# A new order in the head, a moved high copy and paired channel sums in an eight-core NNMF convolution block

## The chip, the cores and the metric

The kernel runs as one program on the eight NeuronCores of one Trainium2 chip; each core takes one image of the batch. The metric is device time in microseconds of the slowest core. Three runs of the kernel before gave 947.35 to 949.05 us, median 947.76 us.

## The reference, cut to what matters

One layer on x of shape (8, 96, 56, 56), float32:

```python
xn = relu(layernorm over channels of x, with ln1_w, ln1_b)
# nnmf_conv2d: 3x3 kernels, padding 1, 4 groups of 24 channels, 25 iterations
w = abs(weight) / (sum of abs(weight) over its axes 1, 2, 3)
xn = xn / (xn.sum(channels) + 1e-12)
h = full(1 / 96)
for _ in range(25):
    recon = conv_transpose2d(h, w)
    h = h * conv2d(xn / (recon + 1e-12), w)
    h = h / (h.sum(channels) + 1e-12)
x = x + h
out = x + (gelu(layernorm(x) @ w1 + b1) @ w2 + b2)      # per pixel, 96 -> 384 -> 96
```

## The kernel before, in words

**Layout.** A core's 56 image rows are spread over four quadrants of 32 partitions by row modulo 4 (24 channels used in each); along the free axis lie the 4 channel groups, 14 or 15 row slots and 56 columns. The slots are cut in two strips, A (slots 0 to 7) and B (the rest), so there are eight planes, (strip, group), of 448, 392 or 336 columns, and eight PSUM banks, one for each plane. Sums over channels and the layer norm's mean and variance use the banks of groups 2 and 3 of their strip.

**Engines.** Every engine has its own instruction stream, written out by hand, with semaphores between them. What is computed in an iteration of the loop, plane by plane:

- PE: the transposed convolution `recon` of h. h is held as a high and a low half in float16, in two copies: `h_even` and `h_odd`, the same rows moved by two quadrants. `transposed_high` takes six pairs of matmuls for a plane, `transposed_low` three; of each pair one works on 64 output columns of the array with `h_odd`, the other on the other 64 with `h_even` (line 415). Likewise `conv` (line 454) with `r_even` and `r_odd`, in float32, which is two passes for each matmul. `channel_sum` (lines 461, 463) multiplies by a 128 x 128 matrix of -1 in blocks, with the partial sum `usum` first and the last plane second.
- ScalarE (ACT): the reciprocal's seed by Ln and Exp (`recon_seed`, lines 630 and 636), the high half of h (`high_part`, line 656), the shifted ratio of strip B (`copy_ratio`), the seed of the channel sum (lines 580, 583), and for planes A 0 and A 3 the shifted high half.
- DVE: a Newton step on the seed (line 863), the ratio (869), h times conv (877), the channel sum's inverse (884, 887), the normalisation of h (890) and, for the other planes, the shifted copies of the high half: `shift_down` (896) and `shift_up` (900), which together let PE start `transposed_high` of that plane.
- POOL: x times seed (351), partial channel sums (359, 362) and the low half of h (`low_part`, 367).
- SP: DMAs that shift the ratio of strip A and the low halves of both strips.

PE's order in an iteration is: channel sum of B, A's planes (high 0, 1, low 0, high 2, low 1, high 3, low 2, low 3), B's planes, conv B 0, conv A 0 to 3, channel sum of A, conv B 1 to 3.

**The head.** Before the loop x is loaded plane by plane (A from SP's queue, B from ACT's, behind the weights). PE sums the planes for the mean (`x_mean`), DVE centres them (820), ACT squares them (597), PE sums the squares (`variance`), ACT makes the seed of the deviation, DVE finishes it and scales (`scale_to_unit`, 827 to 831), and ACT applies weight, bias and Relu (`affine`, 602). Then x is divided by its own channel sum: `x_sum` on PE, a seed on ACT, `inverse` (814, 815) and `normalise_x` (835) on DVE, with the halo rows set to zero after it (840 to 843). The tap weights are normalised on DVE; their high half is made by ACT (614), the low half by DVE (779), in six blocks, and the weights of the plain convolution by a transpose and six copies (787, 793). The first iteration's transposed convolution of a constant h (`transposed_first`, 440) stands in the head. DVE normalises strip A before its loop and strip B inside iteration 0, behind the first ratio; POOL waits for a whole strip of x before its first product; ACT makes B's `affine` and both `x_sum` seeds between the first recon seeds.

**The tail** is a residual, a second layer norm that goes through DRAM to change its layout, and the two-layer MLP.

Of the kernel before, what the change touches and what calls it, by code (L numbers as in the profile page):

```python
# [45 lines left out]
def nth(it, g):  # L46

    return it * GROUPS + g + 1


def build_nnmf_block(nc, x_shifted, x_phases, w_taps, ln_params, w1, b1, w2, b2, out):
# [17 lines left out]
    with ExitStack() as ctx:  # L69
# [142 lines left out]
        x_scaled = sem("x_scaled")  # L212
        x_ready = sem("x_ready")
# [41 lines left out]

        TAP_BLOCKS = [(q, row) for q in range(4) for row in range(2) if 0 <= row + 2 - q < 3]
# [79 lines left out]
        def _(pool):  # L336
# [12 lines left out]
            def xseed_step(it, s, g):  # L349
                pool.wait_ge(seed_ready[s], nth(it, g))  # L350
                pool.tensor_tensor(seed_plane(xseed, g, s), xn_plane(s, g), seed_plane(seed, g, s), ALU.mult)\  # L351
                    .then_inc(xseed_ready[s], 1)
# [16 lines left out]
            for it in range(N_ITER):  # L369
                if it == 0:  # L370
                    pool.wait_ge(x_ready, A + 1)
                xseed_step(it, A, 0)
                if it == 0:
                    xseed_step(it, A, 1)
                    pool.wait_ge(x_ready, B + 1)
                xseed_step(it, B, 0)
                if it > 0:
                    xseed_step(it, A, 1)
                xseed_step(it, A, 2)
                xseed_step(it, B, 1)  # L380
# [13 lines left out]
        def _(pe):  # L394
            pe.wait_ge(ones_set, 5)

            def ones_sum(dst, srcs, after_each=None, before_each=None):

                for n, src in enumerate(srcs):
                    if before_each:  # L400
                        before_each(n)
                    last = pe.matmul(dst, negones[:, :], src, start=n == 0, stop=n == len(srcs) - 1)  # L402
# [56 lines left out]
            def channel_sum(it, s):  # L459
                pe.wait_ge(part_done[s], (it + 1) * 2)  # L460
                pe.matmul(channel_bank(s), negones[:, :], usum[:, h_slots(s), :], start=True, stop=False)  # L461
                pe.wait_ge(u_ready[s], nth(it, GROUPS - 1))
                pe.matmul(channel_bank(s), negones[:, :], h_plane(s, GROUPS - 1), start=False, stop=True)\  # L463
                    .then_inc(chan_done[s], 1)
# [17 lines left out]

            x_mean(A)
# [15 lines left out]
            transposed_first(B, 1)  # L499
            x_sum(B)  # L500
            pe.wait_ge(x_scaled, GROUPS + 1)
# [71 lines left out]
        def _(act):  # L573
# [36 lines left out]
            act.wait_ge(wt_cleared, 1)  # L610
            act.wait_ge(w_normalised, 1)
            for q, row in TAP_BLOCKS:
                first = 3 * (row + 2 - q)
                last = act.activation(wt_t[Q * q:Q * (q + 1), 0, :, :, row, :],
                                      w_nrm[Q * q:Q * (q + 1)].rearrange("p (g t i) -> p g t i", g=GROUPS, i=Q)
                                      [:, :, first:first + 3, :], ACT.Copy, scale=-W_SCALE)
            last.then_inc(wt_high_set, 1)

            act.wait_ge(guard_set, 1)
            squares(LN_X, A, r_size(A), xn_plane)  # L620
# [48 lines left out]
            for it in range(N_ITER):  # L669
# [69 lines left out]
        def _(dve):  # L739
# [289 lines left out]
```

## Time and profile before

| | |
|---|---|
| median of the runs | 947.76 us |
| profiled execution | 949.66 us |
| its span on the slowest core (core 0) | 947.9 us |
| spans of the eight cores | 943.3 to 947.9 us |
| granted TensorE clock, mean of each core | 0.984 to 0.987 |
| busy: PE, weight loads, DVE | 885.6, 426.7, 646.4 us |
| busy: ACT, POOL | 560.3, 487.2 us |
| chain that ended last, by engine | PE 79%, DVE 11%, ACT 4%, DMA 3% |
| chain, by line | L454 40%, L415 25%, L461 4%, L463 4%, L402 3% |

The span runs from the first to the last instruction of a core; the device time of the same execution lies 1.8 us above it. The profile gives a start and a length for every instruction, and names what ended an engine's idle time. A matmul's end is modelled and overlaps the next one's start, so PE's pace is read from starts. The granted clock is the share of 2.4 GHz at which TensorE was let run.

### The profile page before, as it was taken

Reading aid. Unit: us, or ns where it says so; the run is one execution under the profiler, and the core shown is the slowest. Engines: PE = TensorE matmul, PEld = TensorE weight load, DVE = VectorE, ACT = ScalarE, POOL = GpSimd, SP = SyncE. Lnnn points to the kernel's source line nnn. Section 1 sums busy time; section 2 is a strip of 40 time slices with the busy share of each in tenths; the row PEclk is TensorE's granted clock in tenths of the full one; section 3 lists DMA queues with packets and bytes.
Section 4 is the critical chain, followed back from the end, with each engine's and each line's share of the span. In section 5 each row is a group of like instructions: output and inputs, shape, how many; then the busy total and the mean of one; then the engine's idle time right before and its main releaser. Section 6 shows DMA issues by size and latency. Waiting matters only on the chain.

```text
span 947.9 us, 16680 instructions; the slowest of 8 cores (943.3 to 947.9 us)
## 1 busy us (share of the span) xinstructions
PE 885.6 (93%) x6328; PEld 426.7 (45%) x6328; DVE 646.4 (68%) x1303; ACT 560.3 (59%) x1064; POOL 487.2 (51%) x512
## 2 busy tenths in 40 slices
PE   5699999999999999999999999999999999999587
PEld 2344444434544444454454444445444444444234
DVE  6668767766876866776687676677768667766721
ACT  3537557656755755675575575567557556655252
POOL 1037556555654655565475565556556556555000
PEclk9879999999999999999999999999999999999898
DMA  4033113212212311221231131122123113212242
GB/s 110 11 97 74 37 40 75 47 44 59 62 42 48 76 43 42 67 56 41 54 71 38 42 76 47 38 67 56 44 52 75 34 44 73 47 45 60 77 138 73
DMA packets 58625, 55.07 MB, mean 58 GB/s; under 512 B 16208, under 2 KB 58288, under 8 KB 58416
## 3 DMA queue, kind: packets, MB, share of 16 engines
q1 hardware_dynamic: 52320, 51.40, 22.1%
q10 hardware_dynamic: 6224, 2.60, 1.1%
q8 instruction: 50, 0.82, 0.4%
q14 instruction: 31, 0.25, 0.1%
HBM read 6.63 MB, written 4.42 MB: 12 GB/s over the span
## 4 chain that ended last, share of the span: by engine, by line
PE 79%; DVE 11%; ACT 4%; DMA 3%; POOL 1%; issue 1%; SPq 0%; DVEq 0%
PE ps L454 40%; PE ps L415 25%; PE ps L461 4%; PE ps L463 4%; DVE h L890 3%; PE ps L402 3%; ACT norm L580 2%; ACT norm L583 1%; DVE ps L887 1%; DVE ps L884 1%; POOL xseed L351 1%; DVE h_odd L896 1%; DMA r_odd<-r_even 1%; PE ps L563 1%; DMA n_scratch<-xn 1%
## 5 line engine op out<-in xcount | busy, mean ns | idle before, releaser
L454 PE MATMUL ps<-r_even,wt_c 128*64 128x448 f32 (+1 forms) x1200 | 407.6, 495 | 2.0 <-DMA r_odd<-r_even 1.0
L454 PE MATMUL ps<-r_odd,wt_c 128*64 128x448 f32 (+1 forms) x1200 | 407.6, 495 | 0.0
L415 PE MATMUL ps<-h_odd,wt_t 128*64 128x448 f16 (+1 forms) x1728 | 323.7, 345 | 23.7 <-DVE h_odd L900 22.5
L415 PE MATMUL ps<-h_even,wt_t 128*64 128x448 f16 (+1 forms) x1728 | 323.7, 345 | 0.0
L351 POOL TENSOR_TENSOR xseed<-xn,seed 128x448 f32<-128x448 f32 (+1 forms) x200 | 211.6, 1086 | 128.4 <-ACT seed L636 85.4
L454 PEld LDWEIGHTS ps<-r_even,wt_c 128*64 128x64 f32 x1200 | 161.2, 136 | 218.2 <-issue 135.0
L415 PEld LDWEIGHTS ps<-h_odd,wt_t 128*64 128x64 f16 x1728 | 184.6, 109 | 160.6 <-DVE h_odd L900 32.9
L367 POOL TENSOR_TENSOR h_even<-h,h_even 128x448 f16<-128x448 f32 (+1 forms) x192 | 171.3, 902 | 50.6 <-ACT h_even L656 42.5
L415 PEld LDWEIGHTS ps<-h_even,wt_t 128*64 128x64 f16 x1728 | 184.6, 109 | 0.0
L454 PEld LDWEIGHTS ps<-r_odd,wt_c 128*64 128x64 f32 x1200 | 161.4, 137 | 12.7 <-issue 12.7
L877 DVE TENSOR_TENSOR h<-h,ps 128x336 f32<-128x336 f32 (+1 forms) x192 | 105.0, 558 | 83.3 <-PE ps L454 79.6
L869 DVE SCALAR_TENSOR_TENSOR r_even<-ps,xseed 128x448 f32<-128x448 f32 x200 | 116.8, 595 | 42.3 <-POOL xseed L351 39.0
L630 ACT ACTIVATE seed<-ps,guard 128x448 f32<-128x448 f32 (+1 forms) x200 | 120.5, 602 | 33.3 <-PE ps L415 25.9
L359 POOL TENSOR_TENSOR usum<-h 128x448 f32<-128x448 f32 (+1 forms) x50 | 50.9, 1018 | 171.6 <-DVE h L877 163.2
L863 DVE SCALAR_TENSOR_TENSOR ps<-ps,seed 128x448 f32<-128x448 f32 x200 | 115.3, 597 | 22.0 <-ACT seed L636 21.2
L656 ACT ACTIVATE h_even<-h 128x448 f16<-128x448 f32 (+1 forms) x192 | 95.8, 523 | 41.0 <-DVE h L890 40.1
L580 ACT ACTIVATE norm<-ps,guard 128x448 f32<-128x448 f32 (+2 forms) x56 | 33.0, 589 | 143.3 <-PE ps L463 133.1
L636 ACT ACTIVATE seed<-seed 128x448 f32<-128x448 f32 (+1 forms) x200 | 107.7, 550 | 4.8
L890 DVE SCALAR_TENSOR_TENSOR h<-h,ps 128x448 f32<-128x448 f32 (+1 forms) x200 | 107.5, 559 | 3.0
L645 ACT ACTIVATE r_odd<-r_even 64x336 f32<-64x336 f32 x100 | 48.3, 483 | 48.6 <-DVE r_even L869 48.0
L884 DVE SCALAR_TENSOR_TENSOR ps<-ps,norm 128x448 f32<-128x448 f32 (+1 forms) x50 | 28.7, 574 | 70.4 <-ACT norm L583 70.4
L362 POOL TENSOR_TENSOR usum<-usum,h 128x448 f32<-128x448 f32 (+1 forms) x50 | 50.8, 1017 | 46.4 <-DVE h L877 44.4
(75 smaller groups left out, 637.7 us busy)
## 6 DMA issues: line engine op xcount, KB each, us to landing
r_odd<-r_even SPq DMA_DIRECT2D x100, 116.0 KB, 2.2
h_odd<-h_even SPq DMA_DIRECT2D x192, 60.0 KB, 2.0
r_odd<-r_even SPq DMA_DIRECT2D x100, 101.5 KB, 2.2
h_odd<-h_even SPq DMA_DIRECT2D x192, 45.0 KB, 2.0
x_res<-in_x_phases_dram SPq DMA_DIRECT2D x1, 1568.0 KB, 8.4
xn<-in_x_shifted_dram SPq DMA_DIRECT2D x4, 224.0 KB, 8.9
y_scratch<-h SPq DMA_DIRECT2D x1, 896.0 KB, 4.2
n_scratch<-xn SPq DMA_DIRECT2D x1, 896.0 KB, 4.1
```

Of the source, the lines that this page charges most:

```text
L351: pool.tensor_tensor(seed_plane(xseed, g, s), xn_plane(s, g), seed_plane(seed, g, s), ALU.mult)\
L367: pool.tensor_tensor(low, h_plane(s, g), high, ALU.subtract).then_inc(lo_ready[s], 1)
L415: last = pe.matmul(dst[tile:tile + 64], wt_t[:, w_part, g, kx, :, :] .rearrange("p a b -> p (a b)"), src[:, g, h_part, a:e, col:col + W], ...
L454: last = pe.matmul(dst[tile:tile + 64], wt_c[:, g, kx, :, :].rearrange("p a b -> p (a b)"), src[:, g, a:e, kx:kx + W], start=kx == 0, stop ...
L580: act.activation(dst, src, ACT.Ln, bias=guard[:, eps:eps + 1], scale=factor).then_inc(log_done, 1)
L630: act.activation(seed_plane(seed, g, s), recon_bank(s, g), ACT.Ln, bias=guard[:, eps:eps + 1], scale=-1.0).then_inc(recon_logged[s], 1)
L636: act.activation(dst, dst, ACT.Exp, scale=-1.0).then_inc(seed_ready[s], 1)
L656: act.activation(h_even[:, g, 0, h_slots(s), 2:2 + W], h_plane(s, g), ACT.Copy)\
L863: dve.scalar_tensor_tensor(prod, prod, -eps, seed_plane(seed, g, s), ALU.add, ALU.mult)\
L869: dve.scalar_tensor_tensor(r_even[:, g, r_slots(s), 1:1 + W], recon_bank(s, g), 2.0, seed_plane(xseed, g, s), ALU.add, ALU.mult).then_inc( ...
L877: dve.tensor_tensor(h_plane(s, g), h_plane(s, g), conv_bank(s, g), ALU.mult)\
L890: dve.scalar_tensor_tensor(h_plane(s, g), h_plane(s, g), H_SCALE, channel_bank(s), ALU.mult, ALU.mult).then_inc(h_ready[s], 1)
```

## The change

The head gets another order. PE runs 14 matmuls of the constant matrix with itself before the first mean. ACT makes the high halves of the weights in two pieces, behind the squares of A and of B, and then does both strips' `affine` and both seeds of the `x_sum` before the first recon seed. DVE makes the low halves block by block, the conv weights inside iteration 0, clears the halo rows before x is normalised, and normalises x plane by plane: groups 0 and 1 of both strips before the loop, groups 2 and 3 inside iteration 0. POOL waits for each plane alone. PE's `transposed_first` alternates between the strips, with `x_sum(A)` ahead of it and `x_sum(B)` behind its first plane.

In the loop `shift_down(A, 2)` moves ahead of `channel_inverse(B)`, and `shift_up(A, 2)` ahead of the first two normalisations of B. Every multiplication by the matrix of -1 (channel sums, means, variances) is issued as two matmuls of 64 columns instead of one of 128.

```diff
 # PE
-                    last = pe.matmul(dst, negones[:, :], src, start=n == 0, stop=n == len(srcs) - 1)
+                    for tile in (0, 64):
+                        last = pe.matmul(dst[tile:tile + 64], negones[:, tile:tile + 64], src,
+                                         start=n == 0, stop=n == len(srcs) - 1, skip_group_check=True)
...
+            for _ in range(WARM_UP):
+                pe.matmul(ps[:, 0:128], negones[:, :], negones[:, :], start=True, stop=True)
             x_mean(A)
             x_mean(B)
             variance(LN_X, A, r_size(A))
             variance(LN_X, B, r_size(B))
-            pe.wait_ge(wt_high_set, 1)
-            pe.wait_ge(wt_low_set, 1)
+            x_sum(A)
+            pe.wait_ge(wt_high_set, len(TAP_BLOCKS))
+            pe.wait_ge(wt_low_set, len(TAP_BLOCKS))
...
             transposed_first(A, 0)
+            x_sum(B)
+            transposed_first(B, 0)
             transposed_first(A, 1)
-            x_sum(A)
-
-            pe.wait_ge(x_scaled, 1)
+            transposed_first(B, 1)
             transposed_first(A, 2)
+            pe.wait_ge(x_inverted, A + 1)
             transposed_first(A, 3)
-            transposed_first(B, 0)
-            transposed_first(B, 1)
-            x_sum(B)
-            pe.wait_ge(x_scaled, GROUPS + 1)
+            pe.wait_ge(x_inverted, B + 1)
             transposed_first(B, 2)
             transposed_first(B, 3)
 # ACT
             squares(LN_X, A, r_size(A), xn_plane)
-            act.wait_ge(ln_par_in, 16)
+            high_weights(TAP_BLOCKS[:2])
             deviation_seed(LN_X, A, r_size(A), G_LN1)
             squares(LN_X, B, r_size(B), xn_plane)
+            high_weights(TAP_BLOCKS[2:])
             deviation_seed(LN_X, B, r_size(B), G_LN1)
             affine(LN_X, A, xn_plane, ACT.Relu, 0)
+            affine(LN_X, B, xn_plane, ACT.Relu, 0)
+            x_sum_seed(A)
+            x_sum_seed(B)
...
                     recon_seed(it, A, 0)
+                    recon_seed(it, B, 0)
                     recon_seed(it, A, 1)
-                    x_sum_seed(A)
-                    affine(LN_X, B, xn_plane, ACT.Relu, 0)
                     recon_seed(it, A, 2)
-                    recon_seed(it, B, 0)
-                    x_sum_seed(B)
 # DVE, head
-            low_weights()
+            low_weights(0, TAP_BLOCKS[:2])
             scale_to_unit(0, A, r_size(A), LN1_EPS, xn_plane)
-            conv_weights()
+            low_weights(2, TAP_BLOCKS[2:4])
             scale_to_unit(1, B, r_size(B), LN1_EPS, xn_plane)
+            low_weights(4, TAP_BLOCKS[4:])
...
-            inverse(2, A, r_size(A), EPS)
-            normalise_x(A)
+            dve.transpose(w_tr, w_nrm).then_inc(weight_step, 1)
+            clear_halo(A)
+            x_inverse(A)
+            normalise_x(A, 0)
+            normalise_x(A, 1)
+            clear_halo(B)
+            x_inverse(B)
+            normalise_x(B, 0)
+            normalise_x(B, 1)
 # DVE, iteration 0
                 newton(it, A, 0)
-                newton(it, A, 1)
                 if it > 0:
+                    newton(it, A, 1)
                     shift_high(it - 1, B, 3)
                 ratio(it, A, 0)
-                if it == 0:
-                    inverse(3, B, r_size(B), EPS)
-                    normalise_x(B)
                 newton(it, B, 0)
                 ratio(it, B, 0)
+                if it == 0:
+                    conv_weights()
+                    newton(it, A, 1)
                 ratio(it, A, 1)
                 newton(it, B, 1)
-                newton(it, A, 2)
-                ratio(it, B, 1)
+                if it == 0:
+                    ratio(it, B, 1)
+                    normalise_x(A, 2)
+                    normalise_x(B, 2)
+                    newton(it, A, 2)
+                else:
+                    newton(it, A, 2)
+                    ratio(it, B, 1)
                 ratio(it, A, 2)
+                if it == 0:
+                    normalise_x(A, 3)
+                    normalise_x(B, 3)
 # DVE, every iteration
                     shift_up(it, A, 1)
+                    shift_down(it, A, 2)
                     channel_inverse(it, B)
-                    shift_down(it, A, 2)
+                    shift_up(it, A, 2)
                     normalise(it, B, 0)
                     normalise(it, B, 1)
-                    shift_up(it, A, 2)
```

## Rows read from the trace of the kernel before

**Rows 1.** Busy time by stage (us; instructions in brackets), granted clock, DMA share, GB/s.

```profile
core 0: us, PE busy (x) PEld busy (x) DVE busy (x) ACT busy (x) POOL busy (x), PEclk, DMA share, GB/s
46.00:53.30 7.30, 4.13 (x24) 1.98 (x24) 5.82 (x13) 2.56 (x6) 2.84 (x3) 0.59 0.00 0
...
88.00:880.00 792.00, 767.02 (x5806) 368.11 (x5802) 562.93 (x1126) 490.36 (x936) 457.92 (x467) 1.00 0.23 53
...
99.82:133.37 33.55, 32.54 (x250) 15.54 (x248) 23.92 (x48) 20.96 (x40) 19.59 (x20) 1.00 0.23 53
```

**Rows 2.** Waits of PE in the loop: total us, times, longest.

```profile
PE ps L415 <- DVE h_odd L900: 21.5, 23, 1.0
```

**Rows 3.** Chain of waits in one iteration: start, us, what.

```profile
101.64 5.24 PE ps L454 x36
106.88 0.76 PE ps L461 x2
107.64 0.69 PE ps L463 x2
```

**Rows 4.** Timeline of PE: start, us, what, count, idle before and its releaser.

```profile
110.98 0.36 PE L415 MATMUL ps<-h_odd,wt_t 128*64 128x448 f16 x1
...
112.36 0.38 PE L415 MATMUL ps<-h_odd,wt_t 128*64 128x448 f16 x1 [1.01 <-DVE h_odd L900]
```

**Rows 5.** Timeline of DVE in the same iteration.

```profile
108.69 0.30 DVE L900 COPY h_odd<-h_even 64x448 f16<-64x448 f16 x1
109.44 0.52 DVE L884 SCALAR_TENSOR_TENSOR ps<-ps,norm 128x336 f32<-128x336 f32 x1 [0.45 <-ACT norm L583]
...
110.54 0.52 DVE L896 COPY h_odd<-h_even 64x448 f16<-64x448 f16 x1
111.08 0.92 DVE L890 SCALAR_TENSOR_TENSOR h<-h,ps 128x336 f32<-128x336 f32 x2
112.03 0.27 DVE L900 COPY h_odd<-h_even 64x448 f16<-64x448 f16 x1
...
113.12 0.83 DVE L900 COPY h_odd<-h_even 64x336 f16<-64x336 f16 x1
```

**Rows 6.** Timeline of POOL, whole and in two short windows.

```profile
107.80 3.13 POOL L367 TENSOR_TENSOR h_even<-h,h_even 128x448 f16<-128x448 f32 x3 [0.15 <-ACT h_even L656]
...
108.83 1.01 POOL L367 TENSOR_TENSOR h_even<-h,h_even 128x448 f16<-128x448 f32 x1
...
113.07 0.77 POOL L367 TENSOR_TENSOR h_even<-h,h_even 128x336 f16<-128x336 f32 x1
```

**Rows 7.** Timeline of DVE in the head.

```profile
18.55 3.17 DVE L779 SCALAR_TENSOR_TENSOR wt_t<-h,wt_t 32x384 f16<-32x384 f32 x6
...
27.27 1.99 DVE L793 COPY wt_c<-h 32x384 f32<-32x384 f32 x6
...
31.09 2.00 DVE L831 SCALAR_TENSOR_TENSOR xn<-xn,norm 128x392 f32<-128x392 f32 x4
```

**Rows 8.** Chain of waits in the head.

```profile
7.77 8.85 PE ps L402 x16
...
42.45 2.85 PE ps L402 x8
...
53.34 13.01 PE ps L454 x60
...
67.30 0.79 PE ps L463 x2
```

**Rows 9.** The page's costliest groups: busy us, mean ns of one, idle before.

```profile
L351 POOL TENSOR_TENSOR xseed<-xn,seed 128x448 f32<-128x448 f32 (+1 forms) x200 | 211.6, 1086 | 128.4 <-ACT seed L636 85.4
...
L630 ACT ACTIVATE seed<-ps,guard 128x448 f32<-128x448 f32 (+1 forms) x200 | 120.5, 602 | 33.3 <-PE ps L415 25.9
...
L863 DVE SCALAR_TENSOR_TENSOR ps<-ps,seed 128x448 f32<-128x448 f32 x200 | 115.3, 597 | 22.0 <-ACT seed L636 21.2
...
L645 ACT ACTIVATE r_odd<-r_even 64x336 f32<-64x336 f32 x100 | 48.3, 483 | 48.6 <-DVE r_even L869 48.0
```

**Rows 10.** The page's DMA issues: count, KB each, us to landing.

```profile
h_odd<-h_even SPq DMA_DIRECT2D x192, 45.0 KB, 2.0
```

More of the change, by code:

```diff
@@ L254, in build_nnmf_block @@
         N_PARAM_DMA = 4
+        WARM_UP = 14
         TAP_BLOCKS = [(q, row) for q in range(4) for row in range(2) if 0 <= row + 2 - q < 3]
@@ L460, in channel_sum @@
                 pe.wait_ge(part_done[s], (it + 1) * 2)
-                pe.matmul(channel_bank(s), negones[:, :], usum[:, h_slots(s), :], start=True, stop=False)
+                for tile in (0, 64):
+                    pe.matmul(channel_bank(s)[tile:tile + 64], negones[:, tile:tile + 64], usum[:, h_slots(s), :],
+                              start=True, stop=False, skip_group_check=True)
                 pe.wait_ge(u_ready[s], nth(it, GROUPS - 1))
-                pe.matmul(channel_bank(s), negones[:, :], h_plane(s, GROUPS - 1), start=False, stop=True)\
-                    .then_inc(chan_done[s], 1)
+                for tile in (0, 64):
+                    last = pe.matmul(channel_bank(s)[tile:tile + 64], negones[:, tile:tile + 64],
+                                     h_plane(s, GROUPS - 1), start=False, stop=True, skip_group_check=True)
+                last.then_inc(chan_done[s], 1)
             def x_mean(s):
@@ L608, in x_sum_seed, with high_weights @@
                 norm_seed(s, r_size(s), G_X)
[L610 to L617, printed above, removed]
+            def high_weights(blocks):
+                act.wait_ge(wt_cleared, 1)
+                act.wait_ge(w_normalised, 1)
+                for q, row in blocks:
+                    first = 3 * (row + 2 - q)
+                    act.activation(wt_t[Q * q:Q * (q + 1), 0, :, :, row, :],
+                                   w_nrm[Q * q:Q * (q + 1)].rearrange("p (g t i) -> p g t i", g=GROUPS, i=Q)
+                                   [:, :, first:first + 3, :], ACT.Copy, scale=-W_SCALE).then_inc(wt_high_set, 1)
             act.wait_ge(guard_set, 1)
+            act.wait_ge(ln_par_in, 16)
             squares(LN_X, A, r_size(A), xn_plane)
-            act.wait_ge(ln_par_in, 16)
+            high_weights(TAP_BLOCKS[:2])
             deviation_seed(LN_X, A, r_size(A), G_LN1)
             squares(LN_X, B, r_size(B), xn_plane)
+            high_weights(TAP_BLOCKS[2:])
             deviation_seed(LN_X, B, r_size(B), G_LN1)
             affine(LN_X, A, xn_plane, ACT.Relu, 0)
+            affine(LN_X, B, xn_plane, ACT.Relu, 0)
+            x_sum_seed(A)
+            x_sum_seed(B)
             def recon_log(it, s, g):
@@ L773, in _, with low_weights @@
             dve.wait_ge(w_normalised, 1)
-            def low_weights():
-                dve.wait_ge(wt_high_set, 1)
-                for q, row in TAP_BLOCKS:
+            def low_weights(first_block, blocks):
+                for n, (q, row) in enumerate(blocks):
+                    dve.wait_ge(wt_high_set, first_block + n + 1)
                     first = 3 * (row + 2 - q)
-                    last = dve.scalar_tensor_tensor(
+                    dve.scalar_tensor_tensor(
                         wt_t[Q * q:Q * (q + 1), 1, :, :, row, :],
@@ L808, in norm_strip @@
                 return t[:, R_CUT[s]:R_CUT[s] + slots, :]
-            def inverse(seeds, s, slots, guard_value):
-                total, inv = sum_bank(s, slots), norm_strip(norm, s, slots)
-                dve.wait_ge(norm_seed_ready, seeds + 1)
-                step(dve.scalar_tensor_tensor(total, total, -guard_value, inv, ALU.add, ALU.mult))
-                step(dve.scalar_tensor_tensor(inv, total, 2.0, inv, ALU.add, ALU.mult))
             def centre(ln, s, slots, signal, src, dst):
```

53 lines of the change are left out of this document (30 added, 23 removed).

## Prediction

> **What bounds the kernel now.** I read the busy time by stage first. In the loop TensorE (PE) is busy 767.02 of 792.00 us at a granted clock of 1.00, while VectorE (DVE) has 562.93 and GpSimd (POOL) 457.92; one iteration takes 33.55 us, of which PE is busy 32.54 [rows 1]. So in the loop only what makes PE stand is worth anything. The waits of PE come next: in the loop 21.5 us, 23 waits of at most 1.0, lie before L415 and are ended by DVE's copy of line 900 [rows 2]; it is one in each iteration after the first, 24 in all. The chain of waits then shows where the head hands over to PE: from 53.34 us on, the first conv, it lies on PE up to the first channel sum [rows 8]. Ahead of that point PE is not the bound: in 46.00:53.30 it is busy 4.13 of 7.30 us and the granted clock is 0.59, a mixture of the two levels (1.0 is 2.4 GHz, 0.5 is 1.2) [rows 1]. The head is a chain of DVE, ScalarE (ACT) and PE steps.
>
> **The moved high copy in the loop.** DVE's rows of one iteration show the wait being made [rows 5]. It ends `shift_up(A, 1)` at 109.00 and stands 0.45 us until ACT's norm seed; `channel_inverse(B)` starts at 109.44, `shift_down(A, 2)` at 110.54, two normalisations of B take 0.92 from 111.08, and `shift_up(A, 2)` runs from 112.03 to 112.30. PE issued a pair at 110.98, could have issued the next about 0.19 later, and issues it at 112.36: 1.19 us lost [rows 4].
>
> In the new order `shift_down(A, 2)` stands in the 0.45 us hole and `shift_up(A, 2)` ahead of both normalisations. What the first costs there is not plain. Alone such a copy takes 0.27 us (the one at 112.03); but at 109.03 POOL is inside its low part of A 2 (108.83 to 109.84) [rows 6]. The nearest row is the copy at 113.12: issued 0.05 us after a POOL operation that ran 113.07 to 113.84, it took 0.83 us and ended 0.11 after it [rows 5, 6]. I take that: it ends at 109.96. Then the inverse starts at 109.99 instead of 109.44, `shift_up(A, 2)` 1.10 us later (the inverse's length, 109.44 to 110.54) at 111.09, ends at 111.36, and PE goes on at 111.42: **0.94 us earlier** per iteration. At 0.27 us the inverse is not delayed, PE could go on at 110.87, which is before it is ready: all 1.19 would go.
>
> The Trainium skill has a rule for this choice ("SBUF — State Buffer", section "Who interferes with whom"): a DVE copy that uses both ports and a GpSimd instruction take one port pair exclusively, and the later one is blocked until the earlier is done. The trace agrees with the copy at 113.12, held for 0.83 us. By the rule the sum is 0.94 us an iteration; by the copy's bare 0.27 it would be 1.19.
>
> What is late next? B's planes 0 and 1 are normalised from 111.39 instead of 111.08. PE reaches B 21 pairs after A 2 (21 x 0.19 = 4.0), so at 115.4, and its low part 1.0 later, at 116.4. Plane B 0 has by then been normalised (0.50), copied by ACT (taken like its other activations, 0.60), passed POOL (0.77) and landed by DMA (0.5 to issue, an estimate, and 2.0 to land): 111.39 + 0.50 + 0.60 + 0.77 + 2.5 = 115.8 [rows 5, 6, 9, 10]. That holds with 0.6 us to spare. From B 0 on, ACT's seeds, POOL's products, the ratios and their copies hang on PE's own output and move with it.
>
> **Paired channel sums.** Lines 461 and 463 hold 0.76 + 0.69 us for four passes of 336 columns; a pass of a pair of 64-column tiles takes 5.24 / 18 = 0.29 [rows 3]. Two tiles side by side as in line 454 would need 1.16, so up to 0.29 us a sum, 0.6 an iteration, is in switching. Much of it is waiting anyway: the second half needs the last product. And after the first edit PE still stands 0.2 to 0.3 us at A 2 for a chain that starts at A's sum, so of what PE gains only the sooner end of A's sum counts, one switch or so: I take 0.06. Bounds: 0 and 0.4. If two tiles with the same moving data did not run side by side, it would be a loss of 0.58 for each half.
>
> Loop: 24 x (0.94 + 0.06) = **24 us**; from 12 (half of it) to 38 (1.19 + 0.4). A shorter iteration leaves the DMAs of the low parts less room; a late landing now and then costs PE something: 2 us back.
>
> **The head.** I replay it from these marks. *Until B is scaled.* DVE ends `scale_to_unit(B)` at 33.09 [rows 7]. The tap weights' transpose and the six copies (1.99 us, [rows 7], and some 1.3 for the transpose) leave this stretch for later; of six low weights (3.17) two still stand ahead of B's scaling at a time when DVE would wait, two behind it. That gives 33.1 - 3.3 - 0.2 = 29.6, and 30.6 after the last two (2 x 0.53).
> *PE.* Only then may `transposed_first(A, 0)` start: 6 pairs of 0.19 (1.2), then `x_sum(B)` 2.85 [rows 8]: 34.7.
> *ACT.* The sum's seed and five recon seeds, each two activations of at most 0.60 [rows 9]: 6 x 1.2 = 7.2, then two copies of 0.48 and a little more [rows 9]: 42.9. The first conv starts there, not at 53.34 [rows 8]: 10.4 sooner. DVE's weights copies (behind the ratio of B 0, near 40.6 to 42.6) are just in time.
> *Until the sum of A.* Before, 13.96 us lie between the first conv and line 463 at 67.30 [rows 8]. After, DVE is the bound. The inverse of B runs beside the seed of A 0 (ready at 34.7 + 2.4 = 37.1). Then come two planes of B normalised (1.0, [rows 7]), eight Newton steps and eight ratios (16 x 0.60 = 9.6, [rows 9]), the weights' copies (2.0), four more planes (0.50 for B's, a seventh more for A's: 2.1) and two products (like Newton steps of the smaller size, 1.1): 37.1 + 15.8 = 52.9. POOL's products (1.09 each, [rows 9]) lie beside a normalised plane and a Newton step (0.5 + 0.6), so they hold nothing; without that cover each costs up to 1.1, three times. ACT's last copies (1.0), the last conv of six passes of 0.39 (0.29 for 448 columns instead of 336; 2.3) and its product (0.6) give 56.8: 10.5 sooner. The clock may take some back: PE stands some 2 us before `x_sum(A)`, 1.5 before A 0 and 3 before the conv of A 2, and before the change the clock fell in such stretches [rows 1]. With it and with what passes between dependent steps I charge 2.5 and take **8 us**; bounds 3 (the transposed convolutions and `x_sum(B)` at half clock, and the convs in part) and 10.5.
>
> The 14 constant matmuls cost PE between 0.16 (128 of 448 columns of the mean's 0.55) and 0.55 us a pass, 28 passes: 4.5 to 15.4 us, from about 2 us on (an estimate). The mean runs from 7.77 to 16.62 [rows 8], paced by the loads at first; I take the value near the low end, by which they are hidden behind the loads and let the mean run at the full clock (about 0.4 sooner, in the 0.2 above as far as it counts). At the other end they push the head back by under 3.
> By the Trainium skill (the same section) the rule on ports also holds for a DVE instruction with two SBUF inputs against a GpSimd read; no run here shows it. By it `normalise_x(B, 3)`, issued beside POOL's product, would wait some 0.6 us (an estimate), and the head would give 7.4.
>
> **Sum.** 947.9 - 24 + 2 - 8 - 0.4 (paired sums in the tail, 0 to 1) = 917.5 of span, 30.4 less. The profiled execution took 949.66 us, 1.8 over its span; the median of the runs is 947.76, so 30.4 less gives **917.4** there; I say 917.5.
>
> **Rivals.**
> *PE becomes the whole bound.* The moved copy gets its port at once (0.27 us): 38 in the loop, 904 us. For: two of the copies shown take 0.27 to 0.30. Against: POOL is inside an operation at 109.03.
> *The wait changes its place.* PE stands at B 0 instead, for the low part or the high copy, and half the gain goes: 12 in the loop, 929. For: only 0.6 us to spare. Against: the sum above still closes.
> *The move doesn't do what it says.* The copy is beaten twice, also by POOL's third low part, which ends at 110.93 [rows 6]; it ends at 111.04, the inverse starts at 111.07 and PE goes on at 112.50, 0.14 later than now: 24 x 0.14 = 3.4 lost, with the head 943. Against: no copy shown outlasts the first POOL operation.
> *Slower.* The loop's clock. With the stall gone PE runs without a break; if the chip granted 1.2 GHz for a part of it, every us of PE work there would take two. The point from which it decides is 30 us of PE work, 4% of the loop; at a tenth (78 us) the kernel takes 996. For it speaks only that the clock does fall elsewhere, in stretches where PE stands; against it 792 us at 1.00 [rows 1]. The Trainium skill ("TensorE: Matmul & The Clock Gate", Part 1) says that a die is held under its full clock once three of its cores run dense matmuls; the trace disagrees, with eight cores in this loop and 1.00 granted.
>
> **Chances.** The forecast 0.60 (its own range 911 to 925), PE bound 0.13, wait at B 0.17, beaten twice 0.06, slower 0.04. The range 904 to 934 holds the forecast, the wait at B and half of the first rival. 0.2% is about what a measurement of this kernel can tell from no change. Faster 0.95 (all but the last, less 0.01 for small gains eaten up), the same 0.01, slower 0.04.
>
> **What would show it.** L900 in the waits of PE: 21.5 us should fall to about 5; `shift_down(A, 2)` should last 0.9 and end 0.1 after a POOL operation; the loop's iteration 32.5. The first conv should start near 43 and the first line-463 sum near 58 to 59. A wait of PE on `h_odd` copies of B, on the low parts' DMA, a first conv after 48, or a granted clock under 1.00 in the loop would make it wrong.

## Result: 935.29 us, less than half of the gain that was forecast

The changed kernel takes **935.29 us** (median of 4 runs, 934.28 to 938.64). The ratio to the kernel before, run beside it, is 0.987, 95% interval 0.984 to 0.991. The forecast was 917.5 with a range of 904 to 934: faster, as said, but the time lies just outside the range. By the medians the gain is 947.76 - 935.29 = 12.5 us. In the profiled executions it is 949.66 - 934.28 = 15.4 us (spans 947.9 and 932.5), where 30.4 stood in the sum.

Where the 15.4 us come from can be read off two marks of each core, the start of the first and of the last transposed convolution group in the loop (23 iterations lie between). As means over the eight cores:

| | begins at | 23 iterations | rest |
|---|---|---|---|
| before | 73.66 | 773.39 | 99.02 |
| after | 68.56 | 763.46 | 98.69 |
| gained | 5.1 | 9.9 | 0.3 |
| forecast | 8 | 22 | 0.4 |

Both large terms came out small, the loop by far the most. Busy time by stage of the kernel after, with one late iteration (columns as in [rows 1]):

```profile
core 3: us, PE busy (x) PEld busy (x) DVE busy (x) ACT busy (x) POOL busy (x), PEclk, DMA share, GB/s
53.30:60.00 6.70, 5.55 (x22) 1.99 (x24) 3.19 (x7) 2.02 (x4) 2.42 (x3) 0.75 0.83 200
88.00:880.00 792.00, 763.60 (x6004) 364.84 (x6000) 607.38 (x1138) 491.29 (x938) 456.59 (x465) 1.00 0.22 53
...
550.00:583.34 33.34, 32.35 (x258) 15.52 (x256) 25.84 (x49) 20.92 (x41) 19.66 (x21) 1.00 0.22 54
```

POOL does the same work as before, PE at the same clock; DVE is busy 44 us more in the same 792 us, although the change gives its loop nothing to do. The waits of PE from 88 to 820 us, where nearly all lay in the one group of [rows 2] (20.5 us in this window), are now, but for 0.2 us, these:

```profile
PE ps L458 <- ACT r_odd L660: 8.2, 14, 0.7
PE ps L419 <- DMA h_odd<-h_even: 5.5, 9, 1.0
PE ps L419 <- DVE h_odd L920: 4.1, 15, 0.3
```

The last is the old wait before A 2, cut from 1.0 to 0.3 us: the move works. The first is new. It stands at the convolution of B 0, in nearly every iteration from the ninth on, whose period is 33.34 us; the first eight have no such wait, wait for the landing of a low part instead (of A 0 in the first seven), and take 32.6 to 33.5. (Lines of the new kernel: 419, 458, 466 and 470 were 415, 454, 461 and 463; 883, 889, 904, 907 and 910 were 863, 869, 884, 887 and 890; 355 and 371 were 351 and 367; 644, 650 and 670 were 630, 636 and 656.)

Before, the chain of an iteration whose first pieces [rows 3] show left PE only from 108.33 to 112.36, where ACT and DVE lead to the copy of A 2. In the chain of one of the late iterations (560 to 594 us, shares by line) PE has its convolutions and little more:

```profile
by line: PE ps L458 32.2%; DVE h_odd L920 10.7%; DVE h L910 9.1%; DVE h_odd L916 8.9%; DVE ps L883 4.9%; ACT norm L589 3.8%; DVE r_even L889 3.5%; ACT norm L592 3.4%; ACT h_even L670 3.4%; DVE ps L907 3.2%; DVE ps L904 3.2%; PE ps L470 2.9%
```

Lines 916 and 920 are the 16-bit shift copies (896 and 900 before). A fifth of the chain is copies that take 0.24 us each (0.27 for 448 columns) when they are alone. A copy that takes longer, beside a POOL operation, is called held below. DVE's timeline of that iteration, from the moved copy on:

```profile
567.30 0.94 DVE L916 COPY h_odd<-h_even 64x448 f16<-64x448 f16 x1
...
569.24 0.27 DVE L920 COPY h_odd<-h_even 64x448 f16<-64x448 f16 x1
569.55 1.33 DVE L910 SCALAR_TENSOR_TENSOR h<-h,ps 128x336 f32<-128x336 f32 x3
570.91 0.61 DVE L916 COPY h_odd<-h_even 64x336 f16<-64x336 f16 x1
...
572.61 0.73 DVE L920 COPY h_odd<-h_even 64x336 f16<-64x336 f16 x1
573.37 0.71 DVE L916 COPY h_odd<-h_even 64x336 f16<-64x336 f16 x1
574.10 1.09 DVE L920 COPY h_odd<-h_even 64x336 f16<-64x336 f16 x1
575.22 1.17 DVE L883 SCALAR_TENSOR_TENSOR ps<-ps,seed 128x448 f32<-128x448 f32 x2
576.41 0.24 DVE L916 COPY h_odd<-h_even 64x336 f16<-64x336 f16 x1
576.67 1.09 DVE L920 COPY h_odd<-h_even 64x336 f16<-64x336 f16 x1
577.78 0.62 DVE L889 SCALAR_TENSOR_TENSOR r_even<-ps,xseed 128x448 f32<-128x448 f32 x1
578.33 0.56 DVE L883 SCALAR_TENSOR_TENSOR ps<-ps,seed 128x392 f32<-128x392 f32 x1
578.93 1.10 DVE L889 SCALAR_TENSOR_TENSOR r_even<-ps,xseed 128x392 f32<-128x392 f32 x2
```

and POOL's beside it:

```profile
570.64 3.33 POOL L371 TENSOR_TENSOR h_even<-h,h_even 128x336 f16<-128x336 f32 x4 [1.58 <-ACT h_even L670]
573.94 1.14 POOL L355 TENSOR_TENSOR xseed<-xn,seed 128x448 f32<-128x448 f32 x1
576.63 4.19 POOL L355 TENSOR_TENSOR xseed<-xn,seed 128x392 f32<-128x392 f32 x4 [1.55 <-ACT seed L650]
```

Read them together. The copy at 574.10 is issued inside POOL's x seed of A 0, which ends at 575.08, and ends 0.11 later, at 575.19. The copy at 576.67, second half of `shift_high(B, 3)`, comes 0.04 us after POOL began the x seed of B 0 and is held for 0.84 us. Behind it in DVE's queue stand `ratio(A, 0)`, `newton(B, 0)` and `ratio(B, 0)`; ACT's copy of that ratio ends at 580.55 and PE goes on 0.66 us late:

```profile
580.60 0.50 PE L458 MATMUL ps<-r_even,wt_c 128*64 128x336 f32 x1 [0.66 <-ACT r_odd L660]
```

Before, two of B's eight copies were held (0.83 in [rows 5], and a later one of 0.73); now five. By the rows, the reason lies in what the move took out: B's normalisations 0, 1 and 2 stand in a row now (569.55, x3), ACT's fourth high part follows the third after 0.99 us instead of 1.63, and POOL has the four low parts of B and an x seed with no hole over 0.12 us (570.64 to 575.08), where before it stood 0.50 us ahead of the fourth low part.

In the head the first conv starts at 44.42 instead of 53.34 [rows 8], but the first channel sum's second half only at 61.62 (chain of waits) instead of 67.30:

```profile
54.45 6.42 PE ps L458 x24
60.87 0.75 PE ps L466 x4
61.62 0.97 PE ps L470 x4
```

These twenty-four passes took 6.42 us; the same take 4.56 with the clock at 1.00 (13 fill, below). The granted clock of 53.30:60.00 is 0.75 (table above), a mixture of both levels, after PE had stood still for 3.4 us, its longest wait for ACT's copy of a ratio, ahead of the convolution of A 2. And DVE's rows of the head:

```profile
37.51 1.95 DVE L854 SCALAR_TENSOR_TENSOR xn<-xn,norm 128x392 f32<-128x392 f32 x2
...
41.66 2.70 DVE L802 COPY wt_c<-h 32x384 f32<-32x384 f32 x6
...
48.88 0.62 DVE L889 SCALAR_TENSOR_TENSOR r_even<-ps,xseed 128x448 f32<-128x448 f32 x1 [0.56 <-POOL xseed L355]
...
51.63 0.63 DVE L889 SCALAR_TENSOR_TENSOR r_even<-ps,xseed 128x448 f32<-128x448 f32 x1 [0.57 <-POOL xseed L355]
```

Two planes take 1.95 us beside POOL's x seed, where four took 2.00 without it [rows 7]; the six weight copies take 2.70 instead of 1.99, one of them 1.08 beside an x seed, and the first conv starts when the last is done (44.37); and DVE stands twice for an x seed that POOL can only make once the plane is normalised.

### The profile page after: what moved, and what is told of

The parts are those of the page before. It is cut to its first block, busy times and chain, and to the rows that moved or that the text cites. A ratio compares the mean times of both kernels' runs of the same rounds, so it can differ in the third digit from the quotient of the medians.

```text
span 932.5 us, 17280 instructions; the slowest of 8 cores (928.6 to 932.5 us)
## 1 busy us (share of the span) xinstructions
PE 877.8 (94%) x6636; PEld 422.8 (45%) x6636; DVE 688.1 (74%) x1303; ACT 559.5 (60%) x1064; POOL 490.0 (53%) x512
## 4 chain that ended last, share of the span: by engine, by line
PE 48%; DVE 29%; ACT 11%; DMA 6%; issue 3%; POOL 2%; SPq 1%; POOLq 0%; DVEq 0%; ACTq 0%
PE ps L458 29%; PE ps L419 9%; DVE h L910 6%; DVE h_odd L920 6%; DVE h_odd L916 5%; DMA h_odd<-h_even 3%; PE ps L405 3%; DVE ps L883 3%; PE ps L470 3%; DVE ps L904 3%; DVE ps L907 2%; ACT h_even L670 2%; DVE r_even L889 2%; PE ps L466 2%; ACT norm L589 2%
## 5 line engine op out<-in xcount | busy, mean ns | idle before, releaser
L458 PE MATMUL ps<-r_even,wt_c 128*64 128x448 f32 (+1 forms) x1200 | 406.5, 494 | 14.1 <-ACT r_odd L660 12.2
L910 DVE SCALAR_TENSOR_TENSOR h<-h,ps 128x448 f32<-128x448 f32 (+1 forms) x200 | 105.4, 559 | 2.7
L920 DVE COPY h_odd<-h_even 64x448 f16<-64x448 f16 (+1 forms) x144 | 82.9, 576 | 2.8
L916 DVE COPY h_odd<-h_even 64x448 f16<-64x448 f16 (+1 forms) x144 | 72.5, 503 | 15.5 <-ACT h_even L670 11.7
```

The lines of the kernel that those rows point to most:

```text
L458: last = pe.matmul(dst[tile:tile + 64], wt_c[:, g, kx, :, :].rearrange("p a b -> p (a b)"), src[:, g, a:e, kx:kx + W], start=kx == 0, stop ...
L910: dve.scalar_tensor_tensor(h_plane(s, g), h_plane(s, g), H_SCALE, channel_bank(s), ALU.mult, ALU.mult).then_inc(h_ready[s], 1)
L916: dve.tensor_copy(h_odd[64:128, g, 0, a:e, 2:2 + W], h_even[0:64, g, 0, a:e, 2:2 + W])
L920: dve.tensor_copy(h_odd[0:64, g, 0, a + 1:e + 1, 2:2 + W], h_even[64:128, g, 0, a:e, 2:2 + W])\
```

## Experiments

Theory 1: the held copies of B, and of them the last one, set the loop's 33.34 us. Its rivals: ACT's seeds, a landing, or the paired sums and the head eat the gain. All times below are medians of 4 to 6 runs each (of 12 for the kernel before with B 3 first), with the ratio to the kernel before in the same comparison; "begins" and "loop" are the marks of the table above.

| run | us | ratio, 95% interval | begins | loop |
|---|---|---|---|---|
| move alone | 939.90 | 0.990 (0.989 to 0.992) | 73.17 | 763.71 |
| pairs alone | 945.08 | 0.996 (0.995 to 0.998) | 71.79 | 769.62 |
| head alone | 945.57 | 0.997 (0.995 to 0.998) | 68.95 | 773.19 |
| B 3 first | 921.93 | 0.972 (0.970 to 0.974) | 68.48 | 750.51 |
| small low parts | 921.85 | 0.970 (0.969 to 0.971) | 68.81 | 750.13 |
| B 3 first, old head | 934.96 | 0.984 (0.983 to 0.986) | 72.52 | 757.69 |
| B 3 first, up between | 923.95 | 0.972 (0.971 to 0.974) | 68.21 | 753.08 |
| B 3 first, 5 fill | 919.96 | 0.968 (0.966 to 0.970) | 67.81 | 748.99 |
| B 3 first, 13 fill | 920.72 | 0.970 (0.968 to 0.971) | 66.19 | 751.29 |
| B 3 first, no warm-up | 929.51 | 0.979 (0.977 to 0.981) | 68.57 | 757.26 |
| before, B 3 first | 949.46 | 1.000 (0.999 to 1.001) | 72.74 | 773.05 |
| head order, 7 fill | 918.29 | 0.967 (0.965 to 0.969) | 65.35 | 749.04 |

**The parts one by one.** The kernel before with the move alone:

```diff
-                    channel_inverse(it, B)
                     shift_down(it, A, 2)
-                    normalise(it, B, 0)
-                    normalise(it, B, 1)
+                    channel_inverse(it, B)
                     shift_up(it, A, 2)
+                    normalise(it, B, 0)
+                    normalise(it, B, 1)
```

> The kernel before with one part of the change, the moved copy: shift_down(A,2) ahead of channel_inverse(B), shift_up(A,2) ahead of normalise(B,0). Theory 1 (the copies of strip B in DVE's queue lie beside POOL's operations once the loop runs earlier, each held until a POOL operation ends, and DVE's chain to ratio(B,0) then sets when the convolution of B 0 may start): shift_down(A,2) takes 0.9 us, TensorE's stall before the transposed convolution of A 2 falls from 1.18 to about 0.45 us start to start, but the copies of strip B grow from a sum of 4.4 to 6 or 7 us an iteration with A's, a new stall of 0.5 to 0.8 us opens at the convolution of B 0, and the period falls from 33.55 to only 33.2 to 33.4 us: 940 to 946 us in all. Theory 2 (the move gives its 0.9 us in full, and the paired sums or the new head take half of it back): the period is 32.6 us and the time 922 to 928 us. Theory 3 (the transfer of a low part holds the loop): the transposed convolution waits for a landing by 0.3 us or more in every iteration, period 33.0 to 33.5.

Measured: 939.90 us, 0.1 under theory 1's range. `shift_down(A, 2)` takes 0.94, the copies sum to 5.9 or 6.75 us an iteration, PE waits 8.4 us in 14 waits at the convolution of B 0, and most iterations take 33.37. The loop gains 9.7 us, nearly all that it gains with the whole change (9.9). So neither pairs nor head took anything back; the move limits itself.

The paired sums alone (every multiplication by the matrix of -1 in two tiles, and nothing else):

> The kernel before with one part of the change, the channel sums as pairs of 64 columns in the loop and in the three means. Theory 1: the two stalls at the sums fall from about 0.68 to about 0.36 us an iteration at most, so the period falls by 0 to 0.3 us, and 940 to 948 us in all; the copies of DVE may lengthen here too, as soon as the loop runs earlier. Theory 2 (the pairs cost time): the period grows by 0.3 us or more, 955 us or more.

Measured: 945.08, as theory 1 has it; the loop gains 3.8 and the paired means at most 2 (it begins at 71.79; the three profiled executions with the head of before begin at 72.7 to 73.7). Beside the move the pairs bring next to nothing (9.9 against 9.7): PE may end the sum earlier, but it waits for DVE at B 0.

The new head alone (the changed kernel with the other two undone):

> The changed kernel with the move and the pairs undone, so that the head's new order, the constant matmuls and x plane by plane are left. Theory 1: the first convolution starts at 44 instead of 52 to 53 us, half of that is given back to the half clock at 53 to 60 us and to longer copies and x seeds, the loop keeps its period of 33.55 us, 942 to 944 us in all (4 to 5 us gained). Theory 2 (the head gives the 8 us of the forecast): 939 to 941 us. Theory 3 (the head's order leaves the loop in a slower course): period above 33.55, 947 us or more.

Measured: 945.57, 3.9 us under the kernel before in the same comparison and 1.6 over theory 1's range. It begins 4.7 us earlier and its loop is that of before (773.2).

**The held copy off the path.** The changed kernel, with one line moved:

```diff
+                if it > 0:
+                    shift_high(it - 1, B, 3)
                 newton(it, A, 0)
                 if it > 0:
                     newton(it, A, 1)
-                    shift_high(it - 1, B, 3)
                 ratio(it, A, 0)
```

> The changed kernel with shift_high(B,3) of the iteration before placed ahead of newton(A,0) in place of behind newton(A,1), so that its second copy no longer stands in DVE's queue just ahead of ratio(A,0) when POOL makes the x seed of B 0. Theory 1 (that copy, held for 0.84 us, is the link that sets the 33.34 us): it takes 0.24 us, ratio(A,0), newton(B,0) and ratio(B,0) come 0.3 to 0.8 us earlier, the stall at the convolution of B 0 falls from 0.66 to under 0.2 us, and the period is 32.5 to 33.0 us: 920 to 928 us in all. Rival (the stall belongs to ACT's seeds, to ACT's copy of the ratio, or to a landing): the copies get shorter but the period stays at 33.2 to 33.4 us, 934 to 938 us. If newton(A,0) is late by the copies ahead of it and the seeds hang on it, the time is 938 us or more.

Measured: **921.93 us**, 13.4 less than the changed kernel (in two comparisons, in which the kernel before took 949.46 and 947.76). Its DVE:

```profile
568.64 0.71 DVE L916 COPY h_odd<-h_even 64x336 f16<-64x336 f16 x1
569.37 1.09 DVE L920 COPY h_odd<-h_even 64x336 f16<-64x336 f16 x1
570.49 0.24 DVE L916 COPY h_odd<-h_even 64x336 f16<-64x336 f16 x1
570.75 0.24 DVE L920 COPY h_odd<-h_even 64x336 f16<-64x336 f16 x1
571.02 1.16 DVE L883 SCALAR_TENSOR_TENSOR ps<-ps,seed 128x448 f32<-128x448 f32 x2
```

and its waits of PE from 88 to 820 us:

```profile
PE ps L419 <- DMA h_odd<-h_even: 4.9, 11, 0.7
PE ps L419 <- DVE h_odd L920: 4.1, 15, 0.3
```

The copies at 568.64 and 569.37 are held as before. But those of B 3 now fall in POOL's hole before its x seed of B 0 and take 0.24, as its rows show:

```profile
569.21 1.14 POOL L355 TENSOR_TENSOR xseed<-xn,seed 128x448 f32<-128x448 f32 x1
571.90 6.44 POOL L355 TENSOR_TENSOR xseed<-xn,seed 128x392 f32<-128x392 f32 x6 [1.55 <-ACT seed L650]
```

With them the wait at B 0's convolution is gone, and the period settles at 32.46 us, where the forecast had 32.5 (the mean of all is 32.6, as some iterations still wait for a landing). Theory 1 holds, and it was the last copy alone that counted: the other held ones are as long as before and have slack.

Is the earlier copy a gain of its own? The kernel before, with the same line moved:

> The kernel before, with nothing but shift_high(B,3) of the iteration before placed ahead of newton(A,0). Theory 1 (that copy is on the path only once the loop runs earlier; before, it takes 0.24 us and the copy of A 2 is the bound): the period stays at 33.55 us, 947 to 951 us. Rival (the earlier copy is a gain of its own, whatever the change): a period under 33.3 us, 942 us or less.

Measured: 949.46 against 949.35, ratio 0.9997; period 33.55, with the old wait before A 2 (21.7 us, 22 times). No: that copy became the bound only by the move. Its new place is not a hole there: the first copy of B 3 is held for 1.07 us beside POOL's x seed of A 0, and as DVE has slack behind it, even that costs nothing.

**What holds it.** The changed kernel, with POOL's low parts of strip B shortened:

```diff
-                high, low = (h_even[:, g, part, h_slots(s), 2:2 + W] for part in range(2))
+                wide = W if s == A or it == 0 else 2
+                high, low = (h_even[:, g, part, h_slots(s), 2:2 + wide] for part in range(2))
                 pool.wait_ge(hi_ready[s], nth(it, g))
-                pool.tensor_tensor(low, h_plane(s, g), high, ALU.subtract).then_inc(lo_ready[s], 1)
+                pool.tensor_tensor(low, h_plane(s, g)[:, :, 0:wide], high, ALU.subtract).then_inc(lo_ready[s], 1)
```

> The changed kernel in which POOL's low parts of strip B are cut to 2 of 56 columns from the second iteration on (most of B's low half is left out of the result; the number of operations, waits and transfers stays). Theory 1 (B's shift copies are long because a POOL operation of 0.8 us lies beside them, and DVE's chain behind them sets B 0's convolution): the copies of B 0, B 1 and B 2 that took 0.61, 0.73, 0.71 and 1.09 us take 0.24 to 0.3 us, so the copies of B 3 fall earlier and clear of the x seeds, the stall of 0.66 us at the convolution of B 0 is gone, and the period is 32.2 to 32.8 us: 912 to 926 us in all. Rival (the copies are long for a reason of their own, such as their 64 partitions or ACT and the DMAs in the same memory): they keep 0.6 to 1.1 us and the period stays at 33.3.

Measured: 921.85 us. From the second iteration on POOL's low part of B takes 0.22 us, and every copy of B 0.24 to 0.26; first POOL, then DVE:

```profile
565.60 0.22 POOL L372 TENSOR_TENSOR h_even<-h,h_even 128x12 f16<-128x12 f32 x1 [0.15 <-ACT h_even L671]
```

```profile
565.94 0.24 DVE L921 COPY h_odd<-h_even 64x336 f16<-64x336 f16 x1
566.21 0.24 DVE L917 COPY h_odd<-h_even 64x336 f16<-64x336 f16 x1
566.47 0.25 DVE L921 COPY h_odd<-h_even 64x336 f16<-64x336 f16 x1
```

The same copies with the same operands are short as soon as POOL's operation beside them is short: it is what holds them, and the rival (a length of their own) is out. The copies beside operations that were not cut stay long in the same run: those of B in the first iteration (0.62, 0.73, 0.71 and 1.09), and the moved copy of A 2 in every one (0.94). The Trainium skill's rule for this ("SBUF — State Buffer", section "Who interferes with whom": who comes second to the shared port pair is blocked until the first instruction is done) agrees with these rows. With all of B's copies short the period is again 32.46, so nothing is left in them as long as PE waits at A 2 (4.1 us here too).

**The next bound in the loop.** B 3 first, with `channel_inverse(it, B, between=lambda: shift_up(it, A, 2))`:

> The kernel of the run with shift_high(B,3) first, with shift_up(A,2) between the two halves of channel_inverse(B). There the loop's period is 32.46 us, of which TensorE stands 0.45 us start to start ahead of the transposed convolution of A 2, released by that copy. Theory 1 (it ends 0.34 us earlier, held by POOL's low part of A 3 until about 564.45 instead of ending at 564.79): the stall falls to 0.1 us, period 32.1 us, 914 to 916 us in all. Rival A (the landing of A 0's low part, which TensorE wants just before, is next and as late): period 32.3 to 32.46, 918 to 922 us. Rival B (the copies of strip B slide under other POOL operations and the last is late again): period 32.5 or more, 922 us or more.

Measured: 923.95 us, no gain; theory 1 missed. The time is in rival B's range, but B's copies are as long as without this edit, the last of them 0.24. The copy of A 2 ends at 564.52, near the 564.45 it named, held until POOL's low part of A 3 was done (0.51), and the wait at A 2 is gone. But `normalise(B, 0)` starts some 0.2 us later after the first copy of A 2 than without this edit, and the period settles at 32.60 on another chain (one iteration):

```profile
564.01 0.51 DVE h_odd L920
...
567.09 2.45 POOL h_even L371 x3
569.54 0.48 SPq L300
570.02 0.04 issue
570.07 0.60 SPq L301
...
570.71 0.60 SPq L300
...
571.35 3.18 DMA h_odd<-h_even
574.53 0.04 issue
574.58 0.70 PE ps L419 x6
```

That is rival A in kind (a landing), with another plane than it named: the low part of B 3, through POOL's low parts, three DMA issues of SP and a landing after 3.18 us.

**The head.** B 3 first, with constant matmuls in the standstill ahead of A 2's convolution:

```diff
+                    if it == 0 and g == 2:
+                        for _ in range(5):
+                            pe.matmul(recon_bank(B, 1)..., negones[:, :], negones[:, 0:112], ...)
                     conv(it, A, g)
```

> The kernel of the run with shift_high(B,3) first, with five constant matmuls (two passes of 0.19 us each) ahead of the convolution of A 2 in the first iteration, where TensorE stands about 2.4 us (52.1 to 54.5 us) and then works at half clock for some 3 us. Theory (the half clock there follows the standstill, and takes about 1.9 us of the head's forecast 8): the granted clock stays 1.0 from 53 to 60 us, the first transposed convolution of the loop begins 1.5 to 2 us earlier, 919.5 to 921 us in all. Rival (the clock falls for another reason, or what follows waits for the transfer of r anyway): the clock still falls, or the gain is under 0.5 us.

> The run with five constant matmuls, with thirteen of them: the ten passes of that run took 1.37 us in all and left TensorE standing 2.14 us ahead of the convolution of A 2, and the clock fell all the same. Twenty-six passes fill the whole standstill (3.56 us). Theory (the half clock follows the standstill and takes about 1.9 us): the granted clock stays 1.0 from 52 to 62 us on every core, the convolutions of A 2 and A 3 take 4.5 instead of 6.4 us, first transposed convolution of the loop 1 to 2 us earlier than with shift_high(B,3) first alone, 918.5 to 921 us in all. Rival (the clock falls for another reason): half level again at 55 to 59 us, and 922 us.

Measured: 919.96 and 920.72 us. The granted clock of 54 to 60 us was 1.00 on one core of eight without filling, on three with five matmuls (1.37 us of work, 2.14 us of standstill left; the loop begins 0.7 us earlier, not the 1.5 to 2 expected) and on all eight with thirteen; the same stretch on one core each, first without, then with thirteen:

```profile
53.00:60.00 7.00, 4.45 (x16) 1.63 (x18) 4.16 (x9) 2.02 (x4) 2.70 (x3) 0.76 0.70 166
```

```profile
53.00:60.00 7.00, 7.00 (x42) 2.61 (x39) 2.13 (x4) 2.07 (x4) 2.26 (x2) 1.00 0.54 210
```

So the half clock follows the standstill, if not on every core, and costs the head 2.3 us (68.48 to 66.19). The total fell by only 1.2, since the loop of that run was 0.8 longer, with landings late by up to 1.3 us from its fifteenth iteration on.

The planes of x normalised one step ahead of their use, with seven fill matmuls:

> shift_high(B,3) first, seven constant matmuls ahead of the convolution of A 2, and the planes of x normalised in another order in the first iteration: A 2 ahead of newton(B,1), A 3 ahead of newton(A,2), B 2 ahead of newton(A,3), B 3 ahead of ratio(B,2), so that POOL's x seeds of A 2 and A 3 are there when DVE wants them (it stood 0.56 and 0.58 us for them). Theory: ratio(B,2) ends 1 to 1.5 us earlier, the standstill is short enough for the clock to stay up, and the first transposed convolution of the loop starts 2 to 3.5 us earlier than with shift_high(B,3) first alone: 917.5 to 920 us. Rival (normalise and x seed beside each other are held longer, or ratio(B,2) then waits for its own x seed): no earlier than with thirteen constant matmuls alone.

Measured: **918.29 us**, the fastest of all, 0.967 (0.965 to 0.969) of the kernel before. It begins at 65.35, 7.4 to 8.3 us earlier than the three executions with the head of before, where the forecast had 8, which the head thus reaches with two edits more than were forecast. It is 3.1 earlier than B 3 first alone: 2.3 by the clock, as with thirteen, and the other 0.8 go with the x seeds, for which DVE no longer stands.

**What the head does to the loop.** B 3 first with the head of before, and B 3 first without the fourteen warm-up matmuls:

> The kernel of the run with shift_high(B,3) first, with the head of the kernel before in place of the new one (the move, the pairs and the earlier copy stay). Against that run it gives what the new head is worth when TensorE bounds the loop. By the traces (first transposed convolution of the loop 4 to 5 us earlier with the new head): 925 to 927 us, 3.4 to 5 us more than with the new head. If the forecast's 8 us are there once the loop no longer takes them back: 929 to 931 us. If the head is worth nothing in the end: 922 us.

> The kernel of the run with shift_high(B,3) first, without the fourteen constant matmuls ahead of the means of x. Theory A (the clock is up early by them, and the means, variances and the first transposed convolutions run at full clock): without them TensorE is at half clock up to some point past 8 us, and the first convolution starts 0.5 to 2 us later, 922.5 to 924 us. Theory B (the means wait for the transfers of x, and the clock is up before it matters): no difference, 921.5 to 922.5 us.

Measured: 934.96 and 929.51 us, and none of the expectations. The head differs by 4.0 us in the first (begins at 72.52) and not at all in the second, but both loops are 7 us longer, though no instruction of them changed. The chip is not the reason: on the chips of these two runs the loops with small low parts and with 7 fill took 750.1 and 749.0. Waits of PE from 88 to 820 us, old head, then no warm-up:

```profile
PE ps L417 <- DMA h_odd<-h_even: 11.2, 18, 1.2
```

```profile
PE ps L419 <- DMA h_odd<-h_even: 8.0, 13, 1.1
```

Against 4.9 us above, PE waits longer for low parts. What the late transfers have beside them can be read from the traces: two further transfers of 16 KB in each iteration, in a queue that the profile calls `instruction`, here from 75 to 140 us without warm-up (packets, MB, share):

```profile
q8 instruction: 4, 0.07, 0.5%
```

By that name they load instructions. Of the 552 transfers of r and of low parts in the loop, those that take over 2.6 us to land (the medians are 2.2 and 2.0) lie beside such a load nearly always: 48 of 51 on the profiled core of B 3 first, 69 of 69 with the old head, 72 of 73 without warm-up. Of the others one in seven to ten does. Where in the iteration the loads fall drifts slowly and depends on the code ahead of the loop: in its first iteration they start 4.4 and 18.0 us after the first transposed convolution in both of the long loops, and 0.5 and 12.2 us after it in B 3 first. That the loads delay the transfers, and that their place makes the 7 us, is read from this coincidence; no run moved the loads alone.

## Why the prediction was wrong, step by step

- *Loop, moved copy.* Right in itself: the copy takes 0.94 us and ends 0.13 after a POOL operation, the wait before A 2 falls from 1.0 to 0.3. With the obstacle away the loop takes 750.5 (B 3 first) instead of 773.4 us: 22.9, where 24 less 2 was forecast.
- *Loop, "From B 0 on, ACT's seeds, POOL's products, the ratios and their copies hang on PE's own output and move with it".* **This step failed.** It left out that DVE's queue holds eight shift copies of B between the normalisations and `ratio(B, 0)`, and that the rule by which the moved copy was priced (held by a POOL operation beside it) applies to each. Those of B grew from 3.0 to 5.0 us an iteration (4.1 in the first seven), and DVE, not PE, came to set the convolution of B 0. Price: 22 - 9.9 = 12 us, most of the miss. Only plane B 0's path to PE was worked out under "what is late next"; the queue behind it was not.
- *The rival "the wait changes its place"* had the right kind and size (12 us in the loop), at the wrong place: not PE's wait for the transposed convolution of B 0, but for its convolution. With the head's 5.1 for 8 it would have given 932.
- *Paired sums.* 1.4 us (24 x 0.06) forecast, 3.8 alone, none beside the move.
- *Head.* 8 forecast, 5.1 measured, inside its bounds of 3 and 10.5. The 2.5 charged for clock and passing steps was too little: half clock 2.3, x seeds not ready 0.8, and DVE beside POOL (two planes 0.95, the weight copies 0.7) put the first conv at 44.42 instead of 42.9: the weight copies were not "just in time" but last. "POOL's products ... hold nothing" failed at two ratios, 0.56 and 0.57 us each. `normalise_x(B, 0)`, whose two inputs lie in SBUF, was issued 0.09 us after POOL's x seed of A 0, took 1.48 us where one takes 0.50 [rows 7], and ended 0.42 after it. The Trainium skill's rule that the prediction quoted for such an instruction ("SBUF — State Buffer", section "Who interferes with whom") agrees with this row.
- *Constant matmuls ahead of x's means.* Hidden behind the loads, as taken: without them the loop begins at the same time (68.57 and 68.48).
- *Clock of the loop, PE the whole bound, beaten twice.* None occurred: 1.00 was granted, PE still waits at A 2, and the moved copy was held once.

## What to carry to other kernels

Where one wait of the bounding engine is removed, go down the whole queue of the engine that is next, and price each instruction by what will lie beside it in the new timing, not by its length in the old trace; an instruction that was held once in the old trace can be held at every place of its kind. A held instruction matters only where it stands ahead of something on the path, so it can be enough to move it into a hole: one moved line here was worth 13 us, as much as the whole change, and by itself nothing.

## What was not expected of the hardware

- A row of short DVE copies beside a row of POOL operations falls into step with it: each ends some 0.1 us after a POOL operation and the next is issued inside the following one (572.61, 573.37 and 574.10 above). Where a DVE operation was taken out here, the holes in POOL's row closed and DVE's work grew.
- The loop has two courses at the same code, and a late transfer chooses the shorter. On core 3 the last copy of B 3 is always issued 10.45 us after the iteration's first transposed convolution. Where A 0's low part lands in time (2.03 us after its issue), POOL's x seed of B 0 starts at 10.41, the copy is held and the iteration takes 33.34. Where it lands after 2.6 to 3.3 us, in the first seven iterations and one late one, PE and POOL come later, the x seed starts at 10.5 to 11.2, behind the copy, and the iteration takes 32.6 to 33.2.
- Loops that are the same instruction for instruction differed by 7 us with the code ahead of them (750.5, 757.7, 757.3), together with where the instruction loads fell beside their transfers.
